# Folding gamma and the centring of each head into Wq and Wk

## What was changed

Wq and Wk are loaded as they are in the reference (output rows on partitions) into a stretch of the work buffer. A 128 x 128 block matrix, the identity less 1/32 within each head, with its rows scaled by gamma, is made by VectorE; TensorE multiplies each 128 x 128 block of Wq and Wk by it (32 matmuls), and ScalarE copies the products to where the transposed weights lay before (8 copies of 128 x 512). Beta is centred once. For each tile VectorE adds the centred beta as it takes queries and keys out of PSUM; GpSimd's addition and VectorE's sum, scaling and subtraction are gone.

```diff
+        by_head = sq[:, 2 * HID - 2 * P:2 * HID - P]
+        qk_o = [work[:, WORK - 2 * GU + i * KH * HID:WORK - 2 * GU + (i + 1) * KH * HID]
+                .rearrange("p (c n) -> p c n", c=KH) for i in range(2)]
...
-            sp.dma_start(gam[:, :], gamma_row.to_broadcast([TILE, D])).then_inc(rows_in, 16)
+            sp.dma_start(gcol[:, :], gamma).then_inc(rows_in, 16)
             sp.dma_start(bet[:, :], beta_row.to_broadcast([TILE, D])).then_inc(rows_in, 16)
 
             done(sp, x_tp, 0)
             sp.dma_start(xin[0:TILE], tile_rows(x, 1, KI)).then_inc(x_in, 16)
-            for w, s in ((wq, wq_t), (wk, wk_t), (wv, wv_t)):
-                sp.dma_start(w, s.rearrange("(p c) n -> p c n", p=P)).then_inc(w_qkv_in, 16)
+            for w, s in zip(qk_o, (wq_o, wk_o)):
+                sp.dma_start(w, s.rearrange("(c p) n -> p c n", p=P)).then_inc(qk_o_in, 16)
+            sp.dma_start(wv, wv_t.rearrange("(p c) n -> p c n", p=P)).then_inc(w_qkv_in, 16)
...
-            def add_beta(t):
-                for b in range(2):
-                    pool_done(qk_g, 2 * t + b)
-                    half = qk[0:TILE, b * HID:(b + 1) * HID].rearrange("p (h d) -> p h d", d=D)
-                    nc.gpsimd.tensor_tensor(half, half, bcast_head(bet), ALU.add).then_inc(qk_b, 1)
...
             def qk_squared(t):
-                done(act_, qk_c, t)
+                done(act_, qk_g, 2 * t + 1)
...
+            def folded(i, c):
+                done(act_, fold_mm, i * KH + c)
+                nc.scalar.copy((wq, wk)[i][:, c, :], bank[(0, 1, 6, 7)[c]][:, :]).then_inc(fold_ev, 1)
+
             root(1, h_mv, h_sd, 0, eps_tok)
+            folded(0, 0)
+            folded(0, 1)
             root(2, a_mv, a_sd, 0, eps)
+            folded(0, 2)
+            folded(0, 3)
+            for c in range(KH):
+                folded(1, c)
             a_turned(0)
...
-            def by_gamma(t, b):
+            def with_beta(t, b):
 
                 done(v, qkv_mm, 3 * t + b)
                 reusable(v, qk_tp, 2 * t + b, 2)
                 nc.vector.tensor_tensor(
                     qk[0:TILE, b * HID:(b + 1) * HID].rearrange("p (h d) -> p h d", d=D),
                     bank[4 + b][0:TILE, :].rearrange("p (h d) -> p h d", d=D),
-                    gam[:, :].unsqueeze(1).to_broadcast([TILE, HEADS, D]), ALU.mult).then_inc(qk_g, 1)
-
-            def qk_centred(t):
-
-                done(v, qk_b, 2 * t + 1)
-                nc.vector.tensor_reduce(hsum[:, :], heads(qk), AX.X, ALU.add).then_inc(qk_s, 1)
-                done(v, qk_s, t)
-                nc.vector.tensor_scalar(hsum[:, :], hsum[:, :], 1.0 / D, None, ALU.mult).then_inc(qk_m, 1)
-                done(v, qk_m, t)
-                nc.vector.tensor_tensor(heads(qk), heads(qk), per_head(hsum[:, :]), ALU.subtract).then_inc(qk_c, 1)
+                    bcast_head(bet), ALU.add).then_inc(qk_g, 1)
...
             patch_stats(0)
             v.wait_ge(consts, 2)
             for h in range(2):
                 nc.vector.memset(out_half[CAP * h:CAP * h + CAP, :], float(h * ALL - 1))
+            nc.vector.memset(by_head, 0.0).then_inc(head_ok, 1)
+            v.wait_ge(head_ok, 1)
+            for b in range(P // D):
+                ins = nc.vector.memset(by_head[D * b:D * b + D, D * b:D * b + D], -1.0 / D)
+            ins.then_inc(head_ok, 1)
+            v.wait_ge(head_ok, 2)
+            nc.vector.tensor_tensor(by_head, by_head, ident[:, :], ALU.add).then_inc(head_ok, 1)
+            v.wait_ge(head_ok, 3)
+            v.wait_ge(rows_in, 80)
+            nc.vector.tensor_scalar(by_head, by_head, gcol[:, 0:1], None, ALU.mult).then_inc(head_ok, 1)
+            nc.vector.tensor_reduce(hvar[:, 0:1], bet[:, :], AX.X, ALU.add).then_inc(bet_ok, 1)
+            v.wait_ge(bet_ok, 1)
+            nc.vector.tensor_scalar(hvar[:, 0:1], hvar[:, 0:1], 1.0 / D, None, ALU.mult).then_inc(bet_ok, 1)
+            v.wait_ge(bet_ok, 2)
+            nc.vector.tensor_scalar(bet[:, :], bet[:, :], hvar[:, 0:1], None, ALU.subtract).then_inc(bet_ok, 1)
+            v.wait_ge(bet_ok, 3)
             nc.vector.tensor_reduce(own_slot[:, :], ident[:, :].rearrange("p (g s) -> p s g", s=SPAN), AX.X, ALU.add)
             patch_norm(0)
             patch_stats(1)
...
             patches(1)
             tokens(1, (0, KI // 2))
+            pe.wait_ge(qk_o_in, 32)
+            done(pe, head_ok, 3)
+            for i in range(2):
+                of = qk_o[i].rearrange("p j (q c) -> p j c q", c=KH)
+                for c in range(KH):
+                    if i:
+                        done(pe, fold_ev, c)
+                    for j in range(KH):
+                        ins = pe.matmul(bank[(0, 1, 6, 7)[c]][:, j * P:(j + 1) * P], of[:, j, c, :], by_head,
+                                        start=True, stop=True)
+                    ins.then_inc(fold_mm, 1)
             a_columns(0)
-            pe.wait_ge(w_qkv_in, 48)
+            done(pe, fold_ev, 2 * KH - 1)
+            pe.wait_ge(w_qkv_in, 16)
             pe.wait_ge(w_o_in, 32)
```

More of the change, by code:

```diff
@@ L36, with build @@
 BANK = 512
-def build(nc, x, w_tok, b_tok, g1, b1, g2, b2, wq_t, wk_t, wv_t, wo_t, gamma, beta, gate_t,
+def build(nc, x, w_tok, b_tok, g1, b1, g2, b2, wq_o, wk_o, wv_t, wo_t, gamma, beta, gate_t,
           w_gate, w_up, w_down, sw_gate, sw_up, sw_down, out):
@@ L44, in build @@
     KI, KH = IN // P, HID // P
-    D = gamma.shape[0]
+    D = beta.shape[0]
     HEADS = HID // D
@@ L199, in build @@
         wslot = [ring_slot(ring0), ring_slot(ring1), third]
-        gam = sb("gam", [TILE, D])
+        gcol = sb("gcol", [P, 1])
         bet = sb("bet", [TILE, D])
@@ L215, in build @@
         rs = sb("rs", [TILE, 4])
-        hsum = sb("hsum", [TILE, 2 * HEADS])
         hvar = sb("hvar", [TILE, 2 * HEADS])
@@ L249, in build @@
         w_qkv_in = sem("w_qkv_in")
+        qk_o_in = sem("qk_o_in")
+        head_ok = sem("head_ok")
+        bet_ok = sem("bet_ok")
+        fold_mm = sem("fold_mm")
+        fold_ev = sem("fold_ev")
         w_o_in = sem("w_o_in")
@@ L272, in build @@
         qk_g = sem("qk_g")
-        qk_b = sem("qk_b")
-        qk_s = sem("qk_s"); qk_m = sem("qk_m"); qk_c = sem("qk_c")
         qk_sq = sem("qk_sq"); qk_v = sem("qk_v", 1); qk_sd = sem("qk_sd"); qk_r = sem("qk_r")
@@ L340, in tile_rows @@
             return a[bass.ds(t * TILE, TILE), :].rearrange("t (c q) -> t c q", c=c)
-        gamma_row = gamma.rearrange("(a d) -> a d", a=1)
         beta_row = beta.rearrange("(a d) -> a d", a=1)
@@ L441, in _ @@
             sp.wait_ge(zero_out, ZEROED)
+            done(sp, fold_mm, 2 * KH - 1)
             for k in range(4):
@@ L521, in _ @@
             nc.gpsimd.memset(listed, 0.0).then_inc(consts, 1)
-            pool.wait_ge(rows_in, 80)
-            def add_beta(t):
-                for b in range(2):
-                    pool_done(qk_g, 2 * t + b)
-                    half = qk[0:TILE, b * HID:(b + 1) * HID].rearrange("p (h d) -> p h d", d=D)
-                    nc.gpsimd.tensor_tensor(half, half, bcast_head(bet), ALU.add).then_inc(qk_b, 1)
             def mask_scores(t):
@@ L547, in _ @@
                 pool.dma_start(out[a:a + 2 * P, :].rearrange("(p r) n -> p (r n)", p=P), zeros).then_inc(zero_out, 16)
-            add_beta(0)
-            with pool.Fori(0, TILES - 1) as t:
+            with pool.Fori(0, TILES) as t:
                 mask_scores(t)
-                add_beta(t + 1)
-            mask_scores(TILES - 1)
             def gather(q, pair):
@@ L1002, in dense_turn @@
                 if not last:
-                    by_gamma(t + 1, 0)
+                    with_beta(t + 1, 0)
                 if more:
@@ L1006, in dense_turn @@
                 if not last:
-                    by_gamma(t + 1, 1)
+                    with_beta(t + 1, 1)
                 if not first:
@@ L1010, in dense_turn @@
                 if not last:
-                    qk_centred(t + 1)
                     qk_variance(t + 1)
@@ L1030, in _ @@
             token_norm(0)
-            by_gamma(0, 0)
-            by_gamma(0, 1)
-            qk_centred(0)
+            with_beta(0, 0)
+            with_beta(0, 1)
             qk_variance(0)
@@ L1425, in _ @@
                 expert_turn(q, EPAIRS - ROUND + q, ROUNDS - 1)
-_INS = ['x', 'w_tok', 'b_tok', 'g1', 'b1', 'g2', 'b2', 'wq_t', 'wk_t', 'wv_t', 'wo_t', 'gamma', 'beta', 'gate_t',
+_INS = ['x', 'w_tok', 'b_tok', 'g1', 'b1', 'g2', 'b2', 'wq_o', 'wk_o', 'wv_t', 'wo_t', 'gamma', 'beta', 'gate_t',
         'w_gate', 'w_up', 'w_down', 'sw_gate', 'sw_up', 'sw_down']
@@ L1444, in layout @@
         'g2': a['L0_tok_g2'].reshape(1, -1), 'b2': a['L0_tok_b2'].reshape(1, -1),
-        'wq_t': a['L0_attn_Wq'].T, 'wk_t': a['L0_attn_Wk'].T, 'wv_t': a['L0_attn_Wv'].T, 'wo_t': a['L0_attn_Wo'].T.reshape(4, 4, -1, a['L0_attn_Wo'].shape[0]).transpose(1, 0, 2, 3).reshape(a['L0_attn_Wo'].T.shape),
-        'gamma': a['L0_attn_gamma'], 'beta': a['L0_attn_beta'], 'gate_t': a['L0_ffn_gate_w'].T,
```

(2 more changed lines are left out.)

## The computation

```python
x = layer_norm(x, g1, b1); h = layer_norm(x @ W + b, g2, b2)        # 960 x 1024 -> 960 x 512
def _feature_map(x, gamma, beta):
    return _layer_norm(x * gamma + beta)                            # over D = 32, eps 1e-5
q = (a @ Wq.T).reshape(b, t, H, D); k = ...; v = ...                # a = layer_norm(h), H = 16
q = _feature_map(q, gamma, beta); k = _feature_map(k, gamma, beta)
attn = where(tril, (q k^T / sqrt(D)) ** 2, 0)
h = h + (attn v / (sum(attn) + 1e-5)) @ Wo.T
h = h + moe(layer_norm(h))                                          # 64 experts, top 6, and a shared one
```

## The kernel as it stood

| | before |
|---|---|
| median of 3 runs (lowest to highest) | 833.27 us (831.03 to 843.39) |
| the profiled execution | 827.18 us, span 825.6 us |
| TensorE busy | 672.4 us (81%) |
| VectorE busy | 311.8 us (38%) |
| ScalarE busy | 155.5 us (19%) |
| GpSimd busy | 170.2 us (21%) |
| HBM read over the span | 165.27 MB, DMA mean 221 GB/s |
| DMA share of its engines, 60 to 300 us / 360 to 826 us | 0.16 / 0.95 |
| VectorE busy, 60 to 300 us / 360 to 826 us | 199.47 of 240 us / 58.09 of 466 us |

### Its profile

How to read it: one execution, slowest core, us unless ns; L and a number is a source line. 1 busy time by engine, 2 the same in 40 slices (tenths; PEclk the granted TensorE clock), 3 DMA queues, 4 the chain that set the end, 5 groups by cost and what they waited for, 6 DMA issues and landing times.

```text
span 825.6 us, 10802 instructions
## 1 busy us (share of the span) xinstructions
PE 672.4 (81%) x3520; PEld 336.6 (41%) x3520; DVE 311.8 (38%) x649; ACT 155.5 (19%) x349; POOL 170.2 (21%) x146
## 2 busy tenths in 40 slices
PE   4879879898988965699997997987987979878940
PEld 2344444444444443344443533533434434434410
DVE  2367989897898864511110110111111111110100
ACT  2122242222224121111111111111111111111110
POOL 2321412212131220213212112121121211210110
PEclk9979898897989857799999999999999999999985
DMA  8911410101102045589999999999999999999945
GB/s 283 409 54 37 152 48 0 48 12 36 37 10 94 1 164 201 181 301 291 329 340 324 325 345 308 336 346 313 368 336 337 360 330 315 320 309 317 315 106 101
DMA packets 60879, 182.47 MB, mean 221 GB/s; under 512 B 7058, under 2 KB 7186, under 8 KB 60218
## 3 DMA queue, kind: packets, MB, share of 16 engines
q1 hardware_dynamic: 50890, 158.06, 53.9%
q0 software_dynamic: 9968, 24.14, 13.7%
HBM read 165.27 MB, written 18.87 MB: 223 GB/s over the span
## 4 chain that ended last, share of the span: by engine, by line
DMA 48%; PE 25%; DVE 12%; issue 7%; ACT 3%; POOL 1%; SPq 0%; DVEq 0%; POOLq 0%; ACTq 0%
PE bank L1145 9%; DMA ring<-in_w_down 9%; DMA work<-in_w_down 9%; DMA work<-in_w_gate 8%; DMA ring<-in_w_gate 7%; DMA ring<-in_w_up 7%; DMA work<-in_w_up 6%; PE bank L1163 3%; DVE work L967 3%; PE bank L1357 3%; PE bank L1140 3%; PE bank L1267 2%; ACT work L668 1%; PE bank L1378 1%; POOL work L537 1%
## 5 line engine op out<-in xcount | busy, mean ns | idle before, releaser
L1145 PE MATMUL bank<-wmem,work 128*120 128x512 f32 x256 | 121.2, 627 | 0.9 <-ACT work L641 0.9
L1100 DVE COPY work<-bank 128x256 f32<-128x256 f32 x32 | 13.6, 425 | 273.5 <-PE bank L1365 273.5
L583 POOL DMA_INDIRECT out<-work,list_out x32 | 50.9, 1592 | 301.9 <-ACT work L748 185.4
L1357 PE MATMUL bank<-ring,work 128*64 128x352 f32 x512 | 82.0, 464 | 16.6 <-DMA ring<-in_w_up 14.5
L1357 PE MATMUL bank<-work 128*64 128x352 f32 x488 | 79.2, 462 | 18.5 <-DMA work<-in_w_up 13.7
L1267 PE MATMUL bank<-wmem,work 128*120 128x352 f32 x256 | 82.2, 476 | 0.7 <-DVE work L982 0.7
L1145 PEld LDWEIGHTS bank<-wmem,work 128*120 128x120 f32 x256 | 48.1, 195 | 60.7 <-issue 59.8
L537 POOL TENSOR_TENSOR work<-work,seen 120x480 f32<-120x480 f32 x32 | 45.5, 1450 | 128.9 <-ACT work L668 128.9
L1163 PE MATMUL bank<-wmem,work 128*120 128x512 f32 x128 | 61.2, 624 | 5.9 <-issue 3.0
L1357 PEld LDWEIGHTS bank<-ring,work 128*64 128x64 f32 x512 | 40.1, 138 | 60.3 <-issue 42.9
L1357 PEld LDWEIGHTS bank<-work 128*64 128x64 f32 x488 | 38.1, 136 | 60.9 <-issue 45.0
(11 more groups left out here) (134 smaller groups left out, 716.7 us busy)
## 6 DMA issues: line engine op xcount, KB each, us to landing
ring<-in_w_gate SPq DMA_DIRECT2D x32, 704.0 KB, 7.1
ring<-in_w_up SPq DMA_DIRECT2D x32, 704.0 KB, 6.3
work<-in_w_up SPq DMA_DIRECT2D x31, 704.0 KB, 5.8
work<-in_w_gate SPq DMA_DIRECT2D x30, 704.0 KB, 7.0
ring<-in_w_down SPq DMA_DIRECT2D x32, 512.0 KB, 5.7
work<-in_w_down SPq DMA_DIRECT2D x31, 512.0 KB, 5.3
ring<-in_w_down SPq DMA_DIRECT2D x16, 384.0 KB, 7.4
work<-in_w_down SPq DMA_DIRECT2D x15, 384.0 KB, 6.4
```

The source lines that it names most:

```text
L583: nc.gpsimd.indirect_dma_start(out=out, out_offset=bass.IndirectOffsetOnAxis(ap=list_out[:, q:q + 1], axis=0), in_=ys[q], in_offset=None, ...
L1145: ins = pe.matmul(b[0:TILE, 0:cols], of[:, c, :], w[:, c, :], start=(c == 0), stop=(c == n - 1))
L1357: ins = pe.matmul(bank[b][CAP * h:CAP * h + CAP, 0:I], xgT[i][:, c, CAP * h:CAP * h + CAP], w[h][:, c, :], start=(c == 0), stop=(c == KH - 1))
```

## Forecast, written ahead of the run

The dense part's eight tiles run through VectorE, TensorE and ScalarE with no slack, the experts streaming weights behind. The sum was 833.3 + 17.6 lost at the start - 10 gained, about 841 us, range 831 to 850.

## Timing with the edit

Run time went up by 1.2%.

| | before | after |
|---|---|---|
| median of 20 runs (lowest to highest) | 833.12 us (826.74 to 843.39) | 839.7 us (835.41 to 845.5) |
| ratio to before, 95% interval | | 1.0115 (1.009 to 1.0141) |
| the profiled execution | 827.18 us, span 825.6 us | 842.45 us, span 840.7 us |
| VectorE busy | 311.8 us | 281.3 us |
| GpSimd busy | 170.2 us | 150.7 us |

The account below looks back on a forecast made before the run.

Parts of the forecast that it names:

- the turns: Dense token tiles: the square moves up by 1.3 us in each of seven, 0.9 in the first; about 10 us gained.
- wait for the rows at the start: Before the first patches: VectorE waits for all five row loads, so their normalisation starts some 9.4 us later.
- fold before the first queries: Between the tokens and the first qkv: 32 fold matmuls, 64 instructions at the small gate products' pace, 8.2 us lost.
- reaches the end: From dense part through expert part: whatever the dense part gains or loses reaches the end, 7.6 us lost.
- The first tile: First of the eight dense tiles, where no patches stand ahead of the square: about 0.9 us gained.
- The strongest way to the other side: Dense tiles: patches and square both move up, 2.7 us off each of eight, row loads early, only fold paid; 820 us.

## Review

### Why the prediction was right, and which term of it was mis-sized

The main cause of the slower kernel is work put ahead of the first queries: they start at 55.46 us instead of 31.59. Of these 23.9 us, 9.2 are VectorE's wait for the row loads (7.17 us of standing still and the small operations around it) and 14.7 the fold. The eight tiles win only 10.5 us back, and the start of the experts is 13.4 us later (355.81 against 342.44). With the turns kept and both additions taken out (which leaves out gamma and the centring) the kernel took 823.3 us, 1.7% less than before (0.9 to 2.6); with the wait alone added to the kernel before it took 842.5 us, 1.1% more.

The time forecast was 841 us, and 839.7 was measured. Step by step:

| step | forecast | measured |
|---|---|---|
| wait for the rows at the start | 9.4 us lost | 9.2 us (16.50 against 7.31) |
| fold before the first queries | 8.2 us lost | 14.7 us (23.9 less 9.2) |
| the turns | 10 us won | 10.5 us (310.9 to 300.4 us) |
| reaches the end | 7.6 us | 13.4 us at the first gather; 9.6 us by the ratio (7.5 to 11.7) |

**The wait was seen right.** The prediction read when the last of the row loads, beta, lands and when the first patches had been normalised before, and saw that the new wait ties the one to the other. In the kernel after, VectorE idles 7.17 us until beta is there. With the wait moved behind the patches the kernel took 833.0 us, a ratio to before of 1.0028. That the weight loads are issued later too is true (19.69 instead of 10.49 us) but costs nothing: the fold's weights land at about 29 us (20.14 + 8.8), the fold begins at 39.16.

**The fold was the mis-sized term.** It was priced at the pace of small products whose stationary columns lie side by side, 127 ns for each instruction. The fold takes every fourth column of Wq and Wk, and went at 234 ns (14.97 us for 64): each weight load took 330 ns (64 of them in 15 us, so neighbours overlap). With adjacent columns, in a run that permuted the input features for it, the load took 192 ns and the fold 7.31 us, close to the 8.2 counted, at the same granted clock of 1.00; that run took 834.95 us, a ratio to before of 1.0015. The shape of an operand was compared and its step in memory was not.

The Trainium skill's page "Advanced Engine Details and Errata", section "SBUF Cachelines", says that a line is 16 bytes and that at least two hits on a line are needed to hide the memory's latency. A step of four fp32 elements puts each on a line of its own, and the trace fits: 330 ns against 192. No run tried a step of two or three, so that the lines are the cause is not shown.

**The turns were right in mechanism, and in size as a sum.** 2.7 us of VectorE's work were taken away per tile (GpSimd's additions ended ahead of that stretch, beside other work of VectorE), but only 1.3 were counted, since ScalarE takes the next patches before it squares. So it is: in one turn of the kernel after the patches end at 166.80 us, the square follows directly, and VectorE, done with its part, waits 4.66 us. The chain of a turn now runs over TensorE's third product and ScalarE, which the change does not shorten.

Tile by tile the gain was not as even as counted. In the five middle turns the first two products of TensorE vary with its granted clock (8.9 us at 0.79, 7.3 at 0.97); without them a turn took 27.8 us before and 26.6 after, 1.2 won against 1.3 counted, and 26.6 as well in the three other runs with these turns. The first tile won 1.0 us up to its square (0.9 counted). The first turn, without its three products, took 21.7 us before and after: there the chain already ran over the third product, and nothing was won where 1.3 was counted. The last turn has no patches, and there about twice the count came: from its first product to the residual 17.4 us before (272.24 to 289.61), 14.7 after (289.05 to 303.71). That the sum of 10 us was met is thus in part two errors that cancel.

**The strongest way to the other side did not come about.** It had the row loads land early, the patches move up with the square, and all 2.7 us come off each tile, because GpSimd no longer works beside VectorE. The loads landed at about 15.0 us. VectorE did get faster: normalising a patch tile took 812 ns at the median instead of 1886, and the one-hot pair 2.36 us instead of 3.28. But TensorE turns the patches only behind its third product (from 163.09 us in the turn told above, the product ending there), so none of this moves them.

The page "SBUF — State Buffer" of the Trainium skill, section "Who interferes with whom", says that VectorE in a mode that reads and writes through two ports shares one pair with GpSimd, and that the later of the two stands still meanwhile. The trace agrees in size: the normalisation lost 1.07 us beside a GpSimd addition of 1.26. It shows neither the mode nor that order: VectorE's row begins 0.07 us before GpSimd's (171.11 and 171.18 us), and it was VectorE that lost.

**Luck in the total, and what stays open.** With the fold at its measured 14.7 us, the forecast's own sum would have been about 847 us (833.3 + 9.4 + 14.7 - 10), 7.7 above the median; that 841 met it is in part luck. About 3 of these 7.7 us lie in the base: the sum began at 833.3, while the ratio puts the kernel before at 830.2 (839.7 / 1.0115).

The rest is the gap between the 13.4 us of delay in the two profiled executions and the 9.6 of the ratio, whose interval ends at 11.7. These two executions exaggerate: the one of before ran 5.9 us below its median, the one of after 2.7 above. The stretch from the first queries to the first gather took 300.4 us in the kernel after, but 297.7 to 298.9 in three runs with the same turns; in the kernel before it took 310.9, and 311.0 with the wait alone added. So a usual delay would be 10.7 to 11.9 us (an estimate: 13.4 less the difference). The spread goes with the clock: the first two products of the five middle turns took 40.3 us together in the kernel after, at granted clocks of 0.79 to 0.93, and 37.2 at 0.94 to 0.97 with the wait moved. Why the granted clock differs between the runs stays open.

### What to carry to other kernels

A wait put into an engine's stream holds up everything behind it: place it in front of the first instruction that needs the data, and look up in the trace when that data lands. Work moved out of a loop into the start is paid on the path in full, while the loop gives back only what the next chain leaves: here 2.7 us of removed work per tile were worth 1.2 in the middle turns. For a matmul price the layout of the stationary operand as well as its shape.

### What the runs showed of the hardware that was not expected

- An fp32 weight load of 128 columns took 330 ns with a step of four elements (16 bytes) between the columns and 192 ns with adjacent ones. It was not hidden behind 128-column products: they came every 234 ns instead of every 114, at a granted clock of 1.00 both times.
- VectorE's normalisation of a 120 x 1024 tile took 812 ns alone and 1886 ns at the median beside GpSimd's addition of two SBUF tensors.
- The same two products of TensorE (16 instructions) took 8.94 us at a mean granted clock of 0.79 and 7.27 at 0.97, in two runs of the same turn; a mean below 1.00 mixes the levels of 2.4 and 1.2 GHz.
